# Attention output turned by VectorE's block transposes instead of TensorE's, with the output product in two halves

### What does this kernel compute?

```python
xn = _rms_norm(x, g_norm) * (1.0 + scale) + shift
q, k, v = split_into_heads(xn @ W_qkv)          # 16 heads of 16
q = _rms_norm(q, g_q); k = _rms_norm(k, g_k)
attn = jax.nn.softmax(jnp.einsum('bhqd,bhkd->bhqk', q, k) * d ** (-0.5), axis=-1)
o = jnp.einsum('bhqk,bhkd->bhqd', attn, v)
o = jnp.swapaxes(o, 1, 2).reshape(b, n, dim)
y = o + o @ W_out
# then: y is quantised by its largest value over ALL tokens, and goes through
# w1 (quantised), gelu, w2 (quantised)
```

### What does the change do?

The bank with half a batch's weighted sums is turned by VectorE in 32 x 32 blocks straight out of PSUM: in each block of 32 tokens the tokens are then on the partitions, with the features and the denominator of a head side by side. VectorE takes the reciprocals, normalises, packs two heads into each block of 32 columns, and turns the blocks back. The features come out in another order, so the rows of W_out are loaded in that order, by 16 transfers instead of one, and the identity is added in it. The transposes on TensorE, both PSUM round trips and three semaphores go. The product is made in two halves, at d = 4 and d = 5 instead of d = 6; the matmuls that only keep TensorE running ahead of the last product stay six, now in one group.

```diff
--- before.py
+++ after.py
@@ -148,9 +148,9 @@
         vaug = sb("vaug", [P, T, HEADS, 2 * DH])
         probs = sb("probs", [P, 4, 1024])
         late = sb("late", [P, 4, 2 * D])
-        oT = late[:, 0:2]
-        otm = late[:, 2].rearrange("p (i d) -> p i d", i=TPB)
-        oTn = late[:, 3]
+        o_tok = late[:, 0:2]
+        o_nrm = late[:, 2].rearrange("p (i n) -> p i n", i=2)
+        oTn = late[:, 3].rearrange("p (i n) -> p i n", i=2)
         yT = xnT
         yq = wqkv[:, :, :].rearrange("p k n -> p (k n)")[:, 0:B * S].bitcast(FP16).rearrange("p (k n) -> p k n", k=KD)
         hid = stacks[:, :, :, :].rearrange("p a b n -> p (a b n)").bitcast(F32).rearrange("p (f n) -> p f n", f=FT)
@@ -292,10 +292,8 @@
         exp_done = sem("exp_done")
         pv_done = sem("pv_done")
         o_moved = sem("o_moved")
-        ot_ready = sem("ot_ready")
         o_normed = sem("o_normed")
         oTn_ready = sem("oTn_ready")
-        oTn_moved = sem("oTn_moved")
         wout_ready = sem("wout_ready")
         y_ready = sem("y_ready")
         y_moved = sem("y_moved")
@@ -405,8 +403,15 @@
                     sp.dma_start(row[:, 0:2 * DH], rows[:, 0:2 * DH].broadcast_to([P, 2 * DH])).then_inc(ld_gain, 16)
                     sp.dma_start(wqkv[:, :, :], w_qkv.rearrange("(k p) n -> p k n", p=P)).then_inc(ld_qkv, 16)
             sp.dma_start(row[:, 2 * DH:NROWS], rows[:, 2 * DH:NROWS].broadcast_to([P, NROWS - 2 * DH])).then_inc(ld_row, 16)
-            for dst, src, s in ((w1s, w1, ld_w1), (wout, w_out, ld_out), (w2s, w2, ld_w2), (wsyn, wsyn_t, ld_syn),
-                                (wfin, wout_t, ld_fin), (wk, wk_t, ld_wk), (wo, wo_t, ld_wo)):
+            sp.dma_start(w1s[:, :, :], w1.rearrange("(k p) n -> p k n", p=P)).then_inc(ld_w1, 16)
+            for k in range(KD):
+                for j in range(4):
+                    for g in range(2):
+                        head = 8 * k + 4 * g + j
+                        sp.dma_start(wout[32 * j + DH * g:32 * j + DH * g + DH, k, :],
+                                     w_out[DH * head:DH * head + DH, :]).then_inc(ld_out, 16)
+            for dst, src, s in ((w2s, w2, ld_w2), (wsyn, wsyn_t, ld_syn), (wfin, wout_t, ld_fin), (wk, wk_t, ld_wk),
+                                (wo, wo_t, ld_wo)):
                 sp.dma_start(dst[:, :, :], src.rearrange("(k p) n -> p k n", p=P)).then_inc(s, 16)
             for t in range(T):
                 if t < T - 1:
@@ -901,32 +906,27 @@
 
             def out_weights():
 
-                dve.wait_ge(ld_out, 16)
+                dve.wait_ge(ld_out, 16 * HEADS)
+                by_head = ident[:, :].rearrange("p (j g d) -> p g j d", j=4, g=2)
                 for k in range(KD):
-                    ins = dve.tensor_tensor(wout[:, k, P * k:P * k + P], wout[:, k, P * k:P * k + P], ident[:, :], ALU.add)
+                    own = wout[:, k, P * k:P * k + P].rearrange("p (g j d) -> p g j d", g=2, j=4)
+                    ins = dve.tensor_tensor(own, own, by_head, ALU.add)
                 ins.then_inc(wout_ready, 1)
 
             def move_o(q):
+                i = q % 2
                 dve.wait_ge(pv_done, 2 * q + 2)
+                dve.transpose(o_tok[:, i, :], bank(4 + i)).then_inc(o_moved, 1)
+                dve.wait_ge(o_moved, q + 1)
+                view = o_tok[:, i, :].rearrange("p (g c x) -> p g c x", g=2, x=2 * DH)
+                step(dve.reciprocal(rsum[:, i, :].rearrange("p (g c) -> p g c", g=2), view[:, :, :, DH]))
+                dve.tensor_tensor(o_nrm[:, i, :].rearrange("p (c g d) -> p g c d", g=2, d=DH), view[:, :, :, 0:DH],
+                                  rsum[:, i, :].rearrange("p (g c) -> p g c", g=2).unsqueeze(3)
+                                  .broadcast_to([P, 2, S // 32, DH]), ALU.mult).then_inc(o_normed, 1)
+                dve.wait_ge(o_normed, q + 1)
                 if q >= 2:
-                    dve.wait_ge(ot_ready, TPB * (q // 2))
-                dve.tensor_copy(oT[:, q % 2, :], bank(4 + q % 2)).then_inc(o_moved, 1)
-
-            def norm_o(t):
-                i = t % TPB
-                dve.wait_ge(ot_ready, t + 1)
-                if t >= TPB:
-                    dve.wait_ge(oTn_ready, t // TPB)
-                view = bank(6 + i).rearrange("p (h d) -> p h d", h=HEADS)
-                step(dve.reciprocal(rsum[:, i, :], view[:, :, DH]))
-                dve.tensor_tensor(otm[:, i, :].rearrange("p (h d) -> p h d", h=HEADS), view[:, :, 0:DH],
-                                  rsum[:, i, :].unsqueeze(2).broadcast_to([P, HEADS, DH]), ALU.mult).then_inc(o_normed, 1)
-
-            def move_oTn(b):
-                dve.wait_ge(oTn_ready, b + 1)
-                if b >= 1:
-                    dve.wait_ge(y_ready, b)
-                dve.tensor_copy(oTn[:, :], bank(6)).then_inc(oTn_moved, 1)
+                    dve.wait_ge(y_ready, q // 2)
+                dve.transpose(oTn[:, i, :], o_nrm[:, i, :]).then_inc(oTn_ready, 1)
 
             def move_y(b):
                 dve.wait_ge(y_ready, b + 1)
@@ -956,15 +956,12 @@
             out_weights()
             scale_diagonals()
             for b in range(B):
-                norm_o(TPB * b)
-                norm_o(TPB * b + 1)
                 if b == 0:
                     quantise(w1s, w1q, w1_scaled)
                 if b == 1:
                     weight_sum(1, wfin, ld_fin)
                 if b == 2:
                     ternary_low(wsyn, 0)
-                move_oTn(b)
                 if b + 1 < B:
                     move_o(2 * b + 2)
                 if b == 3:
@@ -1310,39 +1307,23 @@
                                                start=(k == 0), stop=(k == TPB - 1), tile_position=(0, 32 * j))
                 ins.then_inc(pv_done, 1)
 
-            def tokens_first(b):
-                pe.wait_ge(o_moved, 2 * b + 2)
-                if b == 0:
+            def project_out(b, m):
+                pe.wait_ge(oTn_ready, 2 * b + 2)
+                pe.wait_ge(wout_ready, 1)
+                if b >= 1:
+                    pe.wait_ge(y_moved, b)
+                for k in range(KD):
+                    ins = nc.tensor.matmul(bank(7)[:, S * m:S * m + S], wout[:, k, P * m:P * m + P], oTn[:, k, :],
+                                           start=(k == 0), stop=(k == KD - 1))
+                if m == KD - 1:
+                    ins.then_inc(y_ready, 1)
+
+            def transpose_w(i):
+                pe.wait_ge(w_quant, i // KD + 1)
+                if i == 0:
                     pe.wait_ge(kT_moved, T)
                 else:
-                    pe.wait_ge(wT_moved, b)
-                    pe.wait_ge(y_moved, b)
-                for i in range(TPB):
-                    for g in range(4):
-                        ins = nc.tensor.transpose(bank(6 + i)[:, P * g:P * g + P],
-                                                  oT[:, g // 2, S * (g % 2) + P * i:S * (g % 2) + P * i + P], ident[:, :])
-                    ins.then_inc(ot_ready, 1)
-
-            def features_first(b):
-                pe.wait_ge(o_normed, TPB * (b + 1))
-                for k in range(KD):
-                    for i in range(TPB):
-                        ins = nc.tensor.transpose(bank(6)[:, S * k + P * i:S * k + P * i + P],
-                                                  otm[:, i, P * k:P * k + P], ident[:, :])
-                ins.then_inc(oTn_ready, 1)
-
-            def project_out(b):
-                pe.wait_ge(oTn_moved, b + 1)
-                pe.wait_ge(wout_ready, 1)
-                for m in range(KD):
-                    for k in range(KD):
-                        ins = nc.tensor.matmul(bank(7)[:, S * m:S * m + S], wout[:, k, P * m:P * m + P],
-                                               oTn[:, S * k:S * k + S], start=(k == 0), stop=(k == KD - 1))
-                ins.then_inc(y_ready, 1)
-
-            def transpose_w(i):
-                pe.wait_ge(w_quant, i // KD + 1)
-                pe.wait_ge(oTn_moved, i + 1)
+                    pe.wait_ge(wT_moved, i)
                 dst = bank(6).bitcast(FP16)
                 for f in range(FT):
                     src = w1q[:, f, P * i:P * i + P] if i < KD else w2q[:, i - KD, P * f:P * f + P]
@@ -1381,16 +1362,13 @@
                     weigh(u // 2 - 1)
                 b, d = u // PAIRS - 1, u % PAIRS
                 if b >= 0:
-                    if d == 2:
-                        tokens_first(b)
                     if d == 4:
                         if b == B - 1:
-                            keep_warm(4, 0)
-                        features_first(b)
+                            keep_warm(6, 0)
+                        project_out(b, 0)
+                    if d == 5:
+                        project_out(b, 1)
                     if d == 6:
-                        if b == B - 1:
-                            keep_warm(2, 0)
-                        project_out(b)
                         transpose_w(b)
```

### What did one profiled run look like?

One profiled execution on the slowest core, in us unless ns is written; L12 is line 12 of the kernel. 1 busy time (PEld: TensorE's weight loads), 2 busy tenths in 40 slices (PEclk: granted clock), 3 DMA queues, 4 the chain that ended last, 5 costly groups with the idle time before them and its releaser, 6 DMA issues.

```text
span 245.5 us, 3880 instructions
## 1 busy us (share of the span) xinstructions
PE 200.2 (82%) x1356; PEld 118.4 (48%) x1356; DVE 174.3 (71%) x328; ACT 149.2 (61%) x231; POOL 144.2 (59%) x262
## 2 busy tenths in 40 slices
PE   6989997978999988697797867993989894778750
PEld 2646664534555546222584633441347771666440
DVE  2278979698685667898983678748279767569853
ACT  4387777998687713495900016858968787783300
POOL 7009666382000999300031845996995998978885
PEclk9999999999999999999999999998699999799996
DMA  5999600000000000000000000000000000000011
GB/s 136 360 369 396 199 3 1 3 0 3 0 3 3 0 3 0 0 0 0 3 1 0 3 0 0 1 0 3 0 1 1 0 3 21 0 21 24 24 43 43
DMA packets 6676, 10.25 MB, mean 42 GB/s; under 512 B 640, under 2 KB 5504, under 8 KB 6528
## 3 DMA queue, kind: packets, MB, share of 16 engines
q1 hardware_dynamic: 6656, 9.99, 11.7%
HBM read 8.94 MB, written 1.05 MB: 41 GB/s over the span
## 4 chain that ended last, share of the span: by engine, by line
POOL 31%; PE 27%; DVE 17%; issue 10%; ACT 10%; DMA 3%; SPq 1%; POOLq 0%; ACTq 0%; DVEq 0%
POOL ne L543 7%; PE banks L1307 5%; POOL nt L545 3%; DMA xs<-in_x 3%; PE banks L1339 3%; POOL rs L428 3%; PE banks L1259 3%; PE banks L1291 3%; ACT stacks L719 2%; POOL xb L518 2%; POOL xb L513 2%; POOL late L575 2%; POOL late L569 2%; DVE early L1019 2%; POOL wsyn L508 2%
## 5 line engine op out<-in xcount | busy, mean ns | idle before, releaser
L760 ACT ACTIVATE early<-vaug,nt 128x1024 bf16<-128x1024 f32 x40 | 45.7, 1144 | 14.5 <-POOL nt L545 7.8
L1228 PE MATMUL banks<-ident_h 128*128 128x512 f16 x170 | 44.1, 396 | 3.4 <-DVE ident_h L799 2.2
L662 ACT ACTIVATE probs<-banks,nbound 128x1024 f32<-128x1024 f32 x32 | 34.2, 1121 | 8.2 <-PE banks L1291 7.8
L1228 PEld LDWEIGHTS banks<-ident_h 128*128 128x128 f16 x170 | 16.9, 105 | 21.7 <-issue 4.6
L1556 PE MATMUL banks<-wfin,probs 128*128 128x256 f32 x96 | 23.6, 403 | 4.1 <-ACT probs L768 4.1
L1556 PEld LDWEIGHTS banks<-wfin,probs 128*128 128x128 f32 x96 | 18.9, 202 | 7.3 <-issue 3.2
L543 POOL TENSOR_SCALAR ne<-signs,na,nb 128x1 f32<-128x1 f32 x32 | 19.4, 605 | 1.8 <-ACT early L760 1.7
L503 POOL TENSOR_TENSOR xs<-xr,xb 128x256 f32<-128x256 f32 x4 | 2.9, 725 | 26.1 <-DVE xr L1024 26.1
L1307 PE MATMUL banks<-probs,vaug 128*32 128x256 f32 x256 | 17.1, 385 | 0.2 <-ACT probs L662 0.2
L1259 PE MATMUL banks<-wqkv,xnT 128*128 128x512 f32 x32 | 15.5, 607 | 1.5 <-ACT xnT L628 1.1
L1117 DVE SCALAR_TENSOR_TENSOR w1s<-vaug,tpos 128x1024 f32<-128x1024 f32 x8 | 10.3, 1282 | 6.9 <-POOL tpos L550 6.9
(11 more groups left out here) (212 smaller groups left out, 482.7 us busy)
## 6 DMA issues: line engine op xcount, KB each, us to landing
row<-in_rows SPq DMA_DIRECT2D x1, 1536.0 KB, 11.4
xs<-in_x SPq DMA_DIRECT2D x4, 256.0 KB, 8.3
w1s<-in_w SPq DMA_DIRECT2D x1, 1024.0 KB, 13.0
w2s<-in_w SPq DMA_DIRECT2D x1, 1024.0 KB, 9.9
wsyn<-in_wsyn_t SPq DMA_DIRECT2D x1, 1024.0 KB, 11.5
wfin<-in_wout_t SPq DMA_DIRECT2D x1, 1024.0 KB, 13.8
out_x<-late SPq DMA_DIRECT2D x8, 128.0 KB, 1.7
wqkv<-in_w_qkv SPq DMA_DIRECT2D x1, 768.0 KB, 7.9
```

The source lines that it names most:

```text
L662: nc.scalar.activation(probs[:, u % 4, :], pairs[u % 2][:, :], ACT.Exp, bias=nbound[:, 0:1], scale=DH ** -0.5 / QK_SCALE ** 2).then_inc(ex ...
L760: nc.scalar.activation(junk[len(counts) % 2], zp[:, t % 4, :], ACT.Sign, bias=nt[:, t, i:i + 1], accum_out=signs[:, t, i:i + 1]).then_inc( ...
L1228: nc.tensor.matmul(bank(bk), ident_h[:, :], ident_h[:, :].unsqueeze(1).broadcast_to([P, 4, P]), start=True, stop=True)
```

### How fast was the old version?

| what | value |
|---|---|
| median of 3 runs (lowest to highest) | 246.69 us (246.31 to 247.24) |
| the profiled execution's own time, and its span | 247.31 us, 245.5 us |
| TensorE, VectorE, ScalarE, GpSimd busy over the span | 82%, 71%, 61%, 59% |
| busy from 60 to 80 us (inside attention): TensorE, VectorE, ScalarE | 19.02, 13.38, 15.45 us of 20 |
| VectorE copy of a bank (L913), mean of one from 56 to 90 us | 689 ns |
| VectorE reciprocal (L921) and normalising product (L922), mean of one | 251 and 424 ns |
| VectorE copy of the features-first result (L929), mean of one | 688 ns |
| granted TensorE clock from 60 to 150 us | 1.00 |

### What was predicted before the run?

The prediction took TensorE to bound the attention stage, with VectorE bounding its first turn. From 246.7 us it took 2.9 for two periods and 2.3 at the last batch, giving 241.5; plus 0.5 it forecast 242.0 us, range 239.8 to 245.4.

### Faster or slower?

Run time went up by 1.9%.

The changed kernel takes 251.69 us (median of 4 runs, 250.81 to 252.22); the kernel before takes 246.93 us beside it. The ratio is 1.0192, with a 95% interval of 1.0155 to 1.0230: slower by about 4.8 us. The profiled execution took 251.87 us, its span is 250.1 us.

The account below looks back on a forecast made before the run.

Parts of the forecast that it names:

- a term for GpSimd: Whole kernel: 0.5 us added back to the summed time for VectorE's longer queue and GpSimd working beside it.
- VectorE's chain per half batch: Attention stage: with four block transposes more and three evacuations fewer, about 2.0 us, inside VectorE's slack before the product.
- The forecast's way to the slower side: Block transposes of 4-byte data cost over twice a copy, delaying every batch: about 248.5 us; slower by over 0.5%: chance 0.06.
- The first turn gains nothing: First batch: VectorE bounds, a 2.19 us weight sum between 2.0 us halves; product waits to about 60 us, same end.
- Everything behind waits for the last batch's output product: After the attention stage: all later work waits for that product, so the 2.3 us won there counts in the total.
- The block transposes cost about what copies of their size do: VectorE in the attention stage: block transposes taken at the price of equal-sized copies, 0.7 and 0.4 us.
- TensorE and ScalarE are close to level: Later attention periods: TensorE about 9.5 us, ScalarE 8.9 us; periods of 9.75 us, two of them giving 2.9 us.
- At the last batch 2.0 us pass from taking the sum to the product: Last batch, nothing overlapping: the new chain needs 2.0 us instead of 4.28, winning 2.3 us.

### Why was the prediction wrong?

The forecast was 242.0 us (239.8 to 245.4), with a chance of 0.86 for faster; measured were 251.69 us against 246.93, slower by 4.8 us.

**The main cause is VectorE waiting for GpSimd in two places of the critical path, and TensorE coming back from the longer waits at half clock.** One place is the normalising product of the first half batch, the other the conversions of y in front of the first feed-forward product. With GpSimd's two pieces of work moved out of the way, and nothing else altered, the changed kernel took 242.17 us, 9.5 us less. The forecast did have a term for GpSimd: 0.5 us, for VectorE's longer queue and GpSimd beside it together, with no row behind its size. That is the term that was far too small.

**The failed step: VectorE's chain per half batch (block transpose, reciprocal, normalising product, block transpose back) is about 2.0 us.** That took the normalising product at the 0.42 us it had before. But before, it read its numbers from PSUM, and the change makes it a product of two SBUF inputs. GpSimd was 0.85 us into a 3.60 us product over a weight, and VectorE's instruction took 3.02 us, until 0.27 us after GpSimd's end; the chain of this half batch took 4.4 us, where that of the next half took 1.9. At the last batch the two forms can be compared: with one input in PSUM the product took 0.42 and 0.43 us inside a GpSimd instruction, and with both in SBUF (in the changed kernel with only GpSimd's weight product moved) 1.20 us. The forecast's way to the slower side was a dear block transpose; that was not it: the transposes took 0.71 and 0.45 us, as assumed. With GpSimd's product over the weight put behind the first normalising product, the latter took 0.43 us, and the kernel 246.47 us.

**The first turn gains nothing: the first batch's output product waits to about 60 us and ends where it did.** That VectorE is the bound there was right; the size was off, by the collision and by what it did to TensorE's clock, which the forecast did not have. The product started at 62.73 us, and TensorE had then idled 4.19 us. The next 5 us ran at a mean granted clock of 0.52: half a product took 2.04 us instead of 1.06, the weighted values of four heads 1.86 instead of 1.00. With 16 unused matmuls in this wait, the collision left in, the kernel took 249.49 us; 2.2 us of the loss are the clock's. With the collision gone the product started at 59.45 us in one profile and 59.98 in another, and the turn ended at 63.28 and 63.80 us, against 63.62 before: as forecast.

**Everything behind waits for the last batch's output product, so that a shorter attention stage moves the rest forward whole.** This failed too. GpSimd has a chain of its own that begins with a reduction behind VectorE's second sum over a weight and ends with the bias work; it took 28.0 us before (72.3 to 100.3) and 28.9 us after (76.9 to 105.8). From its beginning to the scaling of y passed 98.5 - 72.3 = 26.2 us before and 99.3 - 76.9 = 22.4 us after. So the bias work, which had been nearly done, now ran beside VectorE's conversions of y: 2.49 and 1.45 us instead of 1.10 and 0.60. The feed-forward product began 2.65 us later for it, and again slowly (its first 8 matmuls 3.54 us on the chain, where 4 take 1.04 at full clock; mean granted clock 0.55): at the end of that product the kernel was 4.8 us behind, 1.3 us more than at its start (3.5). With only this bias work put behind the conversions the kernel took 246.83 us. The 1.3 us are read from the trace; no run takes this fall of the clock away by itself. The later start of GpSimd's chain, 4.6 us, comes from the first loss, but it is not what makes the meeting: with the first collision alone removed the chain began at 71.3 us and y's scaling at 94.9 us, and the scaling and conversions still took 5.06 us, where before they took 3.12. It is a loss that comes from the gain: the nearer y comes, the more it meets GpSimd.

**What was right.** The block transposes cost about what copies of their size do (0.71 against 0.69 us, 0.45 against 0.42). In later turns TensorE and ScalarE are close to level: the period from batch to batch fell from 11.21 to 10.02 us, forecast 9.75. At the last batch 2.0 us pass from taking the sum to the product, as forecast, instead of 4.28. The two together were forecast at 5.2 us; in the traces they are 4.4 (31.83 us from the end of the first turn to the end of the last product before, 27.40 after). With both collisions gone the kernel is 4.8 us faster than before, of which about 0.9 us is a collision that the kernel before had in the same conversions (1.27 and 1.10 us for what takes 0.77 and 0.69 alone). The change itself is therefore worth about 3.9 us by estimate; the kernel before with its own collision removed was not run.

**The sum.** At the end of the attention stage: 0.5 at the start, 2.6 for the collision and 2.3 for the clock, less 2 x 1.2 for two periods and less 2.0 to 2.3 at the last batch, gives 0.7 to 1.0 us; the trace shows 0.83. With 2.65 and about 1.3 behind it, 4.8 us: the measured difference. Whether the 0.5 us at the start belong to the sixteen loads stays open: the part of x on the chain took 8.67 us to land in this profile, and 7.92, 8.13 and 8.47 in three others with the same sixteen loads, against 8.16 before.

### What carries over to other kernels?

When a change moves a VectorE operation's inputs from PSUM to SBUF, its old duration may no longer hold: look in the timeline for what GpSimd runs in that moment. Do the same for the two-input and converting operations on the path, everywhere that the shift brings them. Where the two meet, one wait that sends GpSimd's uncritical work behind a short VectorE instruction can be worth more than the instruction (here two waits gave back 9.5 us). A late operand costs twice if TensorE loses its clock in the wait, so a delay in front of TensorE is to be priced with the slow matmuls behind it.

### What did the runs show of the hardware beyond that?

- VectorE's block transposes of 4-byte numbers cost what copies do: 128x512 from PSUM 0.71 us (a copy: 0.69), 128x256 inside SBUF 0.45 us (a copy of 128x256 from PSUM: 0.42).
- Beside the same 3.60 us GpSimd product a VectorE reduction kept its time (2.24 us) and a reciprocal its 0.25 us, while a product of two SBUF inputs took 3.02 us instead of 0.42.
- How long TensorE had idled did not alone decide its granted clock. In the changed kernel it fell from 1.00 to 0.50 about 2.4 us into the idle time of 4.19 us (0.97 from 60 to 61 us, 0.50 from 61 to 62), and behind 100 us only as the idle time of 4.10 us ended (1.00 from 104 to 105 us, 0.50 from 105.5). With the bias work moved it was still 1.00 behind 2.87 us at the first place, with the weight product moved behind 1.61 us.
- The scatter differed by kernel: 10 runs with the bias work moved spread over 3.4 us, 10 runs with the weight product moved over 1.1 us. That the first comes from a wait in which the clock sometimes falls is not shown.
